# Edge records and rows of x moved through the ranking loop, and read in order by the edge stage

## What was changed

Each edge's two node records, its own three values and its two rows of x are gathered by GpSimd into a staging tile inside the rank loop, and scattered to the two sorted positions as soon as those are known, as rows of 275 and 147 words. The scatter stage is gone. The first edge phase reads the sorted rows with ordinary loads from the SyncE queue. The 17 dense rounds of the scatter stage go beside the edge phases: 2 parts for 1 in four phases, 9 for 7 between phases. Gathers have no bound check any more, and scatters to the output hold their bound in one register.

```diff
-DENSE_RANK, DENSE_RECORDS = T // RANK_TILES, 17
-DENSE_REST = DB + LAG - DENSE_RANK - DENSE_RECORDS
+DENSE_RANK = T // RANK_TILES
+DENSE_REST = DB + LAG - DENSE_RANK
...
+RF = 19
+WIDE_D, WIDE_S = 2 * D + RF, D + RF
...
-        rec_d = dram("rec_d", [EP, RF])
-        rec_s = dram("rec_s", [EP, RF])
+        wide_d = dram("wide_d", [EP, WIDE_D])
+        wide_s = dram("wide_s", [EP, WIDE_S])
...
+            idx_n, idx_x = lb("idx_node", [P, 2, T], I32), lb("idx_x", [P, 2, T], I32)
+            pos_i = lb("pos_i", [P, 2, T], I32)
+            stage = [lb(f"stage{b}", [P, RANK_TILES, WIDE_D]) for b in range(3)]
...
+            stage_in, stage_out = fetched.take(ROUNDS, 4 * RANK_TILES), written_out.take(ROUNDS, 2 * RANK_TILES)
...
-                            nc.vector.tensor_tensor(pos[:, k, bass.ds(t, 1)], acc[k][:, 0:1], acc[k][:, 1:2], ALU.add).then_inc(S.did("pos", k), 1)
-                    nc.vector.tensor_copy(idx_i[:, 0:2, :], cols[:, 0:2, :]).then_inc(rec_ready, 1)
-                    nc.vector.tensor_copy(rec[:, :, R_DST], cols[:, 0, :])
-                    nc.vector.tensor_copy(rec[:, :, R_SRC], cols[:, 1, :])
-                    nc.vector.tensor_copy(rec[:, :, R_W], cols[:, 6, :])
-                    nc.vector.tensor_scalar(rec[:, :, 15], cols[:, 0, :], 0.0, None, ALU.mult)
+                            nc.vector.tensor_tensor(pos_i[:, k, bass.ds(t, 1)], acc[k][:, 0:1], acc[k][:, 1:2], ALU.add).then_inc(S.did("pos", k), 1)
+                    nc.vector.tensor_copy(idx_n[:], cols[:, 0:2, :])
+                    nc.vector.tensor_scalar(idx_x[:], cols[:, 0:2, :], float(N - 1), None, ALU.min).then_inc(rec_ready, 1)
...
                 @block.gpsimd
...
+                    def fetch(g):
+                        b = g % 3
+                        if g > 2:
+                            pool.wait_ge(*stage_out.after(g - 3))
+                        ts = slice(g * RANK_TILES, (g + 1) * RANK_TILES)
+                        nc.gpsimd.tensor_copy(stage[b][:, :, 2 * D + R_DST:2 * D + R_W].rearrange("p t k -> p k t"), cols[:, 0:2, ts])
+                        nc.gpsimd.tensor_copy(stage[b][:, :, 2 * D + R_W], cols[:, 6, ts]).then_inc(copied, 1)
+                        for u in range(RANK_TILES):
+                            t = g * RANK_TILES + u
+                            for k in range(2):
+                                for tab, idx, at, w in ((node_tab, idx_n, 2 * D + NF * k, NF), (a["x"], idx_x, D * k, D)):
+                                    nc.gpsimd.indirect_dma_start(
+                                        out=stage[b][:, u, at:at + w], out_offset=None, in_=tab,
+                                        in_offset=bass.IndirectOffsetOnAxis(ap=idx[:, k, t:t + 1].bitcast(U32), axis=0)).then_inc(stage_in.sem(g), 16)
+
+                    def put(g):
+                        b = g % 3
+                        pool.wait_ge(*stage_in.after(g))
+                        pool.wait_ge(copied, g + 1)
+                        for u in range(RANK_TILES):
+                            t = g * RANK_TILES + u
+                            for k, (tab, at) in enumerate(((wide_d, 0), (wide_s, D))):
+                                pool.wait_ge(*S.after("pos", k, t))
+                                nc.gpsimd.indirect_dma_start(
+                                    out=tab, out_offset=bass.IndirectOffsetOnAxis(ap=pos_i[:, k, t:t + 1].bitcast(U32), axis=0),
+                                    in_=stage[b][:, u, at:WIDE_D], in_offset=None).then_inc(stage_out.sem(g), 16)
...
-                    pool.sem_inc(copied, 1)
-                    with pool.Fori(0, T // G) as r:
...
-                        for k in range(2):
-                            for g in range(G):
-                                nc.gpsimd.indirect_dma_start(
-                                    out=got[k][:, g, :], out_offset=None, in_=node_tab,
-                                    in_offset=bass.IndirectOffsetOnAxis(ap=idx_g[:, k, g:g + 1].bitcast(U32), axis=0),
-                                    bounds_check=HI * LO - 1, oob_is_err=False).then_inc(pool_dma.sem, 16)
...
+                    nc.gpsimd.iota(e_pos_i[:], pattern=[[P, T]], base=0, channel_multiplier=1)
+                    fetch(0)
+                    for g in range(1, ROUNDS):
+                        fetch(g)
+                        put(g - 1)
+                    put(ROUNDS - 1)
+                    stage_out.wait_all(pool)
...
-                    with dve.Fori(0, DENSE_RECORDS) as i:
-                        for part in PARTS:
-                            dense_dve(dve, dense2, i, part)
...
-                        for k, tab in enumerate((rec_d, rec_s)):
-                            for g in range(G):
-                                nc.gpsimd.indirect_dma_start(
-                                    out=tab, out_offset=bass.IndirectOffsetOnAxis(ap=idx_g[:, k, g:g + 1].bitcast(U32), axis=0),
-                                    in_=part[:, g, :], in_offset=None, bounds_check=EP - 1, oob_is_err=False).then_inc(pool_dma.sem, 16)
...
-                    sp.dma_start(rd_c[:], rec_d.rearrange("(t p) f -> p t f", p=P)).then_inc(setup_dma.sem, 16)
-                    sp.dma_start(rs_c[:], rec_s.rearrange("(t p) f -> p t f", p=P)).then_inc(setup_dma.sem, 16)
+                    sp.dma_start(rd_c[:], wide_d[:, 2 * D:WIDE_D].rearrange("(t p) f -> p t f", p=P)).then_inc(setup_dma.sem, 16)
+                    sp.dma_start(rs_c[:], wide_s[:, D:WIDE_S].rearrange("(t p) f -> p t f", p=P)).then_inc(setup_dma.sem, 16)
...
-        FILL = [0, 7, 7, 7, 7, 7, 7, 7, 8 * DENSE_REST, 0]
+        out_a_done, out_b_done = ring("out_a_written", 3), written_out
+        FILL = [0, 9, 9, 9, 9, 9, 9, 9, 8 * DENSE_REST, 0]
...
-                                             in_offset=bass.IndirectOffsetOnAxis(ap=ids[:, i * Q + q:i * Q + q + 1].bitcast(U32), axis=0),
-                                             bounds_check=tab.shape[0] - 1, oob_is_err=False).then_inc(arrived.sem(i), 16)
+                                             in_offset=bass.IndirectOffsetOnAxis(ap=ids[:, i * Q + q:i * Q + q + 1].bitcast(U32), axis=0)).then_inc(arrived.sem(i), 16)
...
-                                             in_=src[:, q * D:(q + 1) * D], in_offset=None, bounds_check=N - 1,
+                                             in_=src[:, q * D:(q + 1) * D], in_offset=None, bounds_check=last_row[0],
...
-                for i in range(NB):
-                    if i > 3:
-                        pool.wait_ge(*M.after("resid", i - 4))
-                    gather(pool, GR[i % 4], a["x"], IX["dst"], i, at_dst)
-                    if i > 2:
-                        pool.wait_ge(*M.after("src_turned", i - 3))
-                    gather(pool, GC[i % 3], a["x"], IX["src"], i, at_src)
-                    if i > 3:
-                        pool.wait_ge(*L.after("norm", NBL, i - 4))
-                    gather(pool, GS[i % 4], a["x"], IX["src_s"], i, at_s)
+                pass
...
+                def loads(i):
+                    load_same(sp, M, i, same_d, same)
+                    if i < NB:
+                        if i > 3:
+                            sp.wait_ge(*M.after("resid", i - 4))
+                        sp.dma_start(by_tiles(GR[i % 4][:]), blocks_of(wide_d)[i][:, :, 0:D]).then_inc(at_dst.sem(i), 16)
+                        if i > 2:
+                            sp.wait_ge(*M.after("src_turned", i - 3))
+                        sp.dma_start(by_tiles(GC[i % 3][:]), blocks_of(wide_d)[i][:, :, D:2 * D]).then_inc(at_src.sem(i), 16)
+                        if i > 3:
+                            sp.wait_ge(*L.after("norm", NBL, i - 4))
+                        sp.dma_start(by_tiles(GS[i % 4][:]), blocks_of(wide_s)[i][:, :, 0:D]).then_inc(at_s.sem(i), 16)
+
                 for i in range(2):
-                    load_same(sp, M, i, same_d, same)
+                    loads(i)
                 for r in range(NB + 3):
-                    load_same(sp, M, r + 2, same_d, same)
+                    loads(r + 2)
...
-                lambda: conv_last(tab_y, CO["norm1"], CO["self1"], "L1_W23", "L1_b23", tab_z, x0, 1),
-                lambda: back_phase(x0, 0, x1, 1), lambda: way_phase(x0, 0, x1, 4),
-                lambda: back_phase(x1, 1, x2, 1), lambda: way_phase(x1, 1, x2, 4),
-                lambda: back_phase(x2, 2, x3, 1, resid=x0), lambda: way_phase(x2, 2, x3, 4, resid=x0),
+                lambda: conv_last(tab_y, CO["norm1"], CO["self1"], "L1_W23", "L1_b23", tab_z, x0, 2),
+                lambda: back_phase(x0, 0, x1, 2), lambda: way_phase(x0, 0, x1, 4),
+                lambda: back_phase(x1, 1, x2, 2), lambda: way_phase(x1, 1, x2, 4),
+                lambda: back_phase(x2, 2, x3, 2, resid=x0), lambda: way_phase(x2, 2, x3, 4, resid=x0),
...
+                last_row.append(pool.to_reg(N - 1))
```

(61 more changed lines are left out.)

## The computation

```python
edge_index = jnp.stack([src, dst])
x = _layernorm(x + _L0_gnn_ref(x, edge_index, ...))   # h[dst], h[src] - h[dst], MLP, segment_max over dst
x = _layernorm(x + _L1_gnn_ref(x, edge_index, ...))   # LSTM step, two GCN convolutions, segment_sum
x = _layernorm(x + _L2_gnn_ref(x, ..., src, dst))     # three layers on [x, sums along edges, sums against them]
x = _layernorm(x + _L3_gnn_ref(x, edge_index, edge_weight, ...))  # two weighted GCN convolutions
return x
```

## Where the time went without the edit

| | before |
|---|---|
| median time | 4646.92 us |
| profiled execution, own time | 4649.36 us |
| profiled execution, span of the trace | 4647.6 us |
| mean granted TensorE clock | 0.843 |
| TensorE (PE) busy | 3314.1 us, 71% |
| VectorE (DVE) busy | 3098.6 us, 67% |
| ScalarE (ACT) busy | 2337.6 us, 50% |
| GpSimd (POOL) busy | 2276.2 us, 49% |
| DMA moved | 375.92 MB, 81 GB/s |

### Its profile

The page is one execution under the profiler, slowest core; times in us unless marked ns, Lnnn a source line. Parts: engine busy times, 40 slices in busy tenths (PEclk is TensorE's granted clock), DMA queues, the critical chain, the costliest instruction groups (busy, mean ns, idle before and its releaser), DMA issues. The chain is left out here.

```text
span 4647.6 us, 54828 instructions
## 1 busy us (share of the span) xinstructions
PE 3314.1 (71%) x12193; PEld 1928.6 (41%) x12193; DVE 3098.6 (67%) x9461; ACT 2337.6 (50%) x4535; POOL 2276.2 (49%) x2314
## 2 busy tenths in 40 slices
PE   6577777777766488777669888977777677766543
PEld 3233433343333244354446444544444334444332
DVE  6888888888454466577877665665558665656554
ACT  4444444343555266666764555555555444455443
POOL 0076600000663677553536673756635444347777
PEclk9788888888888799898889999998889877788766
DMA  0000000000111444465536453644336433234422
GB/s 16 16 16 19 17 13 13 13 13 14 32 32 31 86 125 124 112 165 154 130 95 175 93 111 70 164 106 96 86 89 170 100 88 84 71 94 130 120 82 68
DMA packets 498827, 375.92 MB, mean 81 GB/s; under 512 B 82032, under 2 KB 444561, under 8 KB 498520
## 3 DMA queue, kind: packets, MB, share of 16 engines
q1 hardware_dynamic: 429370, 258.50, 20.1%
q0 software_dynamic: 69248, 115.07, 11.9%
HBM read 209.04 MB, written 167.45 MB: 81 GB/s over the span
## 5 line engine op out<-in xcount | busy, mean ns | idle before, releaser
L1226 POOL DMA_INDIRECT got_rows<-tab_x,ix_src_row x392 | 413.6, 1055 | 302.2 <-issue 300.4
L1226 POOL DMA_INDIRECT got_rows<-tab_x,ix_dst_in_s x294 | 306.8, 1043 | 299.1 <-issue 257.8
L1226 POOL DMA_INDIRECT got_more<-tab_back,ix_src_end x294 | 299.4, 1018 | 267.2 <-PE bank L1289 187.7
L398 DVE TENSOR_TENSOR b_dense_lstm<-b_dense_lstm 128x500 f32<-128x500 f32 (+1 forms) x129 | 88.0, 682 | 510.2 <-ACT b_dense_lstm L393 498.4
L1256 DVE TENSOR_TENSOR_SCAN sums<-same,sums,bank 128x512 f32<-128x512 bf16 x264 | 337.0, 1276 | 135.4 <-issue 87.9
L393 ACT ACTIVATE b_dense_block<-bank,b_L_b 128x500 f32<-128x500 f32 x416 | 278.1, 676 | 214.2 <-PE bank L385 213.5
L274 PE MATMUL bank<-ident,out_rows_dense_block 125*128 125x125 f32 x832 | 167.8, 368 | 281.5 <-DVE out_rows_dense_block L354 271.5
L1522 PE MATMUL bank<-ident,got_rows 128*128 128x128 f32 x400 | 128.2, 344 | 336.5 <-DVE sums L1256 307.4
L393 ACT ACTIVATE b_dense_gcn<-bank,b_L_b 128x500 f32<-128x500 f32 x208 | 140.6, 676 | 352.6 <-PE bank L424 202.3
L1050 POOL COPY part<-rec 128x160 f32 x10 | 3.2, 318 | 602.2 <-DVE rec L1024 579.3
L274 PEld LDWEIGHTS bank<-ident,out_rows_dense_block 125*128 125x128 f32 x832 | 135.8, 194 | 342.4 <-issue 330.4
(11 more groups left out here) (385 smaller groups left out, 9885.9 us busy)
## 6 DMA issues: line engine op xcount, KB each, us to landing
dense_rows<-in_x SPq DMA_DIRECT2D x104, 250.0 KB
same<-same_d SPq DMA_DIRECT2D x200, 128.0 KB, 4.6
tab_x<-out_rows_b SPq DMA_DIRECT2D x100, 256.0 KB, 2.7
resid<-tab_x SPq DMA_DIRECT2D x100, 256.0 KB, 3.5
out<-out_rows_dense_last SPq DMA_DIRECT2D x100, 250.0 KB
tab_x<-out_rows_a SPq DMA_DIRECT2D x75, 256.0 KB, 5.9
tab_back<-out_rows_a SPq DMA_DIRECT2D x75, 256.0 KB, 3.5
resid<-tab_z SPq DMA_DIRECT2D x50, 256.0 KB, 3.2
```

Of the source, the lines that this page charges most:

```text
L1226: nc.gpsimd.indirect_dma_start(out=dst[:, q * D:(q + 1) * D], out_offset=None, in_=tab, in_offset=bass.IndirectOffsetOnAxis(ap=ids[:, i * ...
```

## Forecast, written ahead of the run

It took GpSimd's gather issue to bound the first edge phase and TensorE to nearly fill a back phase; 4647 - 341 - 65 + 207 - 8 = 4440 us, between 4340 and 4550 us 8 times in 10.

## On the chip

The kernel now needs 1.0% less time.

The changed kernel takes 4598.74 us (median; 4595.42 to 4601.34) beside 4646.03 us for the kernel before: ratio 0.9898, 95% interval 0.9881 to 0.9915. It is faster, by 47 us, where 207 us were forecast. The first view of the page, busy time by engine, shows almost the same work in 54 us less span; only GpSimd loses some, 185 us.

A forecast was written before the change was run, and what follows sets the result against it.

The forecast's parts named there:

- The scatter stage goes, 341 us off: Scatter stage of 351 us, deleted whole; a tail of 10 us behind the rank loop stays, so 341 us off.
- The rank loop keeps its length: Rank loop: new GpSimd work, 34.8 us a round, fits narrowly in the 37.0 us round, so no change in length.
- The way to slower: Rank loop: issues carrying rows of x take twice 1.10 us, adding 385 us, near 4825 us; any slower result given 0.06.
- The first edge phase gains 65 us: First edge phase, 433 us, bound by GpSimd's gather issue; with ordinary loads TensorE, busy 330 us, comes next: 65 us off.
- The 17 dense rounds add 207 us: Dense rounds moved beside the edge phases: about 12.2 us of TensorE each at a back phase's clock, 207 us added.
- Dropping the bound check, 8 us off: Gathers without a bound check: about 8 us off, counted without a profile row for it.

## Looking back

### Why the prediction was right in its direction and wrong in its size

The main cause of the measured outcome: the 17 dense rounds taken out of the scatter stage cost 416 us beside the edge phases, more than the 335 us that the front of the kernel gained, and more than the 348 us that they took when they were run by themselves. Only the 121 us of the first edge phase, with 13 us at the end, leave the kernel 47 us faster (54 us by the two traces). The forecast of 4440 us missed by 159: the dense rounds cost 209 us more than it had put for them, and the first edge phase, with 56 us more gain than forecast, hid a part of that.

*The scatter stage goes, 341 us off.* Right: the first edge phase starts 335 us earlier, and the tail of the last scatters is 13 us where 10 were estimated.

*The rank loop keeps its length.* Right: 927 us for 924, with 24 GpSimd issues in every round. The way to slower that the prediction named, issues that carry rows of x at twice the time, did not come: they took 1.02 to 1.13 us.

*The first edge phase gains 65 us.* The mechanism, that the phase was paced by GpSimd's issue of gathers, was right, the size too small: 121 us. The forecast took TensorE's 330 us as a floor. That work was done at a mean clock of 0.89, and TensorE had been waiting for gathered rows in the phase's middle (1585 to 1908 us of the kernel before; total us, times, longest):

```profile
PE bank L274 <- DMA got_more<-in_x,ix_src: 62.9, 20, 4.7
```

With ordinary loads these waits are gone, the mean clock is 0.98, nearly all of it at 2.4 GHz, and the same 1177 matmuls take 294 us.

*The 17 dense rounds add 207 us.* This is the step that failed. It priced a dense round by TensorE's busy time, 14.2 us, scaled to the clock of a back phase, 12.2 us. But a round alone takes 20.5 us with TensorE busy 14.2 of them, since its eight parts hang on each other through TensorE, ScalarE and VectorE. In the 15 rounds of the old scatter stage, 308 us, TensorE waited 95 us for the other two, most of it for VectorE's dense norm:

```profile
PE bank L274 <- DVE out_rows_dense_block L354: 73.8, 15, 5.1
PE bank L385 <- ACT b_dense_gcn L393: 11.5, 15, 0.8
PE bank L424 <- DVE dense_h L402: 9.6, 15, 0.6
```

Measured beside the edge work a round cost 24.5 us (416 over 17); alone, with the parts of the kernel before in every phase, 20.5 (348 over 17). The price depends on the phase. The forecast took its clock from the first back phase. There about 30 parts more added 47 us, an estimated 12.5 us for a round of eight, near the forecast's 12.2; in the second they added 67 us, 18 a round. These two have no layer norm. In the two phases with a layer norm about as many parts added 113 and 143 us, an estimated 29 and 38 us a round. The Trainium skill, page "Perfetto Trace Analysis", section "Identifying the Most-Contended Engine", says that matmul busy share is not a good measure of how close TensorE is to its roofline. Its reason is that pipelined matmuls look smaller in a trace, and no run here shows that.

Why it cost even more than alone is shown for the third back phase (`back_phase(x2, 2, ...)` in the diff), which went from 207 to 350 us. With two dense parts in a round TensorE's second part needs ScalarE's answer to the first in the same round. ScalarE works in program order and stood behind the edge block's layer norm, for which it waited 3.45 us in the round shown by the trace; behind TensorE's waiting part stood the next block. With nothing changed but ScalarE's order, dense parts ahead of the norm, the phase fell to 273 us and the kernel to 4493.3 us, ratio 0.9687 (0.9670 to 0.9703); TensorE's waits for ScalarE in the phase's middle fell from 88.3 to 8.7 us. With one part a round, as before, it was 208 us. The Trainium skill, page "TensorE: Matmul & The Clock Gate", the table at its head, calls the queues of ScalarE and VectorE strictly first in, first out; ScalarE's order in the trace agrees: TensorE had finished the tiles of that dense copy by 3398.3 us, and ScalarE took them up at 3402.8, behind the norm. The lower clock, 0.79 for 0.89, goes with TensorE's idling: it came back to 0.86 when the waits went.

The conv phase (`conv_last(..., x0, 2)`) grew from 221 to 334 us. One part a round brought it to 231, ScalarE's dense parts ahead of the norm only to 306. That order took away TensorE's waits for ScalarE there, 31.7 us to 1.8 in the phase's middle, but not those for VectorE, 60.0 and 60.8: the dense norm and the dense LSTM output, each made by VectorE in the round in which TensorE needs it. So the same chain through VectorE is what is left there by the waits; no run removes it alone. With VectorE's dense parts ahead of its norm too the phase took 320 us, and with other pairs of parts in a round, which trade waits for VectorE against waits for ScalarE, 332. The first two back phases took 22 and 27 us more in the run with one part in the two phases with a norm, where their rounds came to hold the same pairs as the conv phase. In the first of them TensorE's wait for VectorE's dense norm was 23.8 us in its middle, for 8.1 in the change; that this is the cause was not tested.

*Dropping the bound check, 8 us off.* The prediction had no row for it; the size is about right. The last two phases have no dense parts and are paced by GpSimd's issues. They lost 13 us, with 14 us less of GpSimd's busy time in them (387 for 401). A gather there issues in a median of 947 ns, for 1000 with the check, which over their 196 gathers makes 10 us; scatters, which keep a bound, issue in 985 and 986 ns for 981 and 988.

### What to carry to other kernels

The price of work laid beside other work is better read from how long it takes alone, along its chain, than from the busy time of the fullest engine; if what it is laid beside also waits in the same in-order queues, it can cost more than alone. Order decides which: the same 17 rounds added 416 us beside the edge phases, 336 run by themselves, and 310 beside the edge phases once ScalarE's dense parts stood ahead of the step that waits (sums over the seven phases that hold dense rounds, against the kernel before). Before putting a second dependent step into one loop round, follow it on every engine: what stands ahead of it there, and whose next step stands behind it. A stage that seems wasteful may be hosting such work almost for free: here 351 us of scatter stage carried 17 rounds that cost 348 by themselves, so deleting it gained next to nothing of its own.

### What the runs showed of the hardware that had not been expected

An indirect DMA of 128 rows cost GpSimd nearly the same issue time for rows from 32 to 1100 bytes: in the mean 1025 ns for gathered rows of 32 bytes, 1077 for 512, 1126 for scattered rows of 1100 bytes; the medians are 947, 947 and 974. Running 600 of them beside the rank loop in place of 200, with DMA traffic up from some 15 to 52 GB/s, lengthened the loop by 3 us in 924. Without a bound check a gather's issue took 947 ns for 1000.
